# A tuned adaLN-LoRA + int4 FFN kernel: shared zeros and scales in the down stage, a third staging place for units, T3 from a kept copy of c

## What was changed

In the down stage the inter rows are dealt to k pairs in another order (row p of k pair kp is pair of columns p * 10 + kp instead of kp * 128 + p), so that one partition keeps its group of 64 over neighbouring k pairs. Zeros and scales are then laid out in HBM for all partitions and loaded once for two k pairs (a phase); they have two places, and from the third phase of each half of the output only 16 of the 128 rows (64 KB) are loaded again. The two loads of the tail have zeros and scales of their own (dsz_last, 512 KB each). Codes have four places throughout, 24 loads instead of 26, and the steps at which the weights are made are spread over steps -5 to 48 instead of -5 to 40. In the condition stage the units of W have three places to land instead of two, the loads of units and of gate and up weights stand in another order, and T3 is made from an fp32 copy of c, which ScalarE keeps, directly from PSUM instead of from T2. In the FFN stage joins and the sum S1 stand ahead of some weights in VectorE's order.

```diff
-MIXED, FULL = PAIRS, PAIRS + 1
+FULL, MIXED = PAIRS, PAIRS + 1
...
-LOADS = (*((0, kp, (0, 1)) for kp in range(8)), (0, 8, (0,)), (0, 9, (0,)), (0, FULL, (0,)),
-         (0, 8, (1,)), (0, 9, (1,)), (0, MIXED, (1,)),
-         *((1, kp, (0, 1)) for kp in range(PAIRS)), (1, FULL, (0,)), (1, MIXED, (1,)))
-STAGE = (0, 1, 0, 1, 0, 1, 0, 3, 2, 1, 0, 2, 1, 0, *((2, 1, 0) * 4))
-USED_AT = (-5, -4, -3, -2, -1, 1, 3, 5, 7, 9, 11, 13, 15, 17, 19, 21, 23, 25, 27, 29, 31, 33, 35, 37, 39, 40)
-EARLY_LOADS = 9
+LOADS = tuple((mh, *codes) for mh in range(2) for codes in
+              (*((kp, (0, 1)) for kp in range(PAIRS)), (FULL, (0,)), (MIXED, (1,))))
+MH_LOADS = PAIRS + 2
+CODES = (0, 1, 0, 1, 0, 1, *(2, 3, 0, 1) * 5)[:2 * MH_LOADS]
+LAST_SUMS = 14
+OWN = (PAIRS, PAIRS + 1, MH_LOADS + PAIRS, MH_LOADS + PAIRS + 1)
+USED_AT = (-5, -4, -3, -2, -1, 1, 3, 5, 7, 9, 11, 16, 18, 21, 24, 27, 29, 31, 34, 37, 40, 43, 46, 48)
+EARLY_LOADS = 8
+PHASES = PAIRS // 2
+SWITCH = 8
+STILL = P - SWITCH * (PHASES - 1)
...
+def phase_of(i):
+    mh, codes, _ = LOADS[i]
+    return mh * PHASES + codes // 2 if codes < PAIRS else None
+def last_load(phase):
+    return phase // PHASES * MH_LOADS + phase % PHASES * 2 + 1
...
-def build(nc, xT, idx, wT, bias, loraA, loraB, guq, gusz, dq, dsz, hsp, out):
+def build(nc, xT, idx, wT, bias, loraA, loraB, guq, gusz, dq, dsz, dsz_last, hsp, out):
...
+        wx = sb("wx", [P, D], F32, 218 * KB)
...
-            return u if u < 2 else 2 + u % 2
+            return u if u < 2 else 2 + (u - 2) % 3
         def w_raw(u):
             if u < 2:
                 return f(raw[:, u, :])
-            q = 2 * (u % 2)
+            if w_stage(u) == 2:
+                return wx[:, :]
+            q = 2 * (w_stage(u) - 3)
             return zz[:, q:q + 2, :].rearrange("p s n -> p (s n)")
         def w_landed(h, u):
-            return (h + 1) * 16 if u < 2 else (h * (KT - 1) + (u - 2) // 2 + 1) * 16
+            per_half = len(range(w_stage(u), HALF_UNITS, 3)) if u > 1 else 1
+            return (h * per_half + (u - 2) // 3 + 1 if u > 1 else h + 1) * 16
...
-            t = STAGE[i]
-            if t < 2:
-                return raw[:, 0, t * NT:(t + 1) * NT]
-            return (zz[:, 0, :] if t == 2 else kept[:, 0, :]).bitcast(I32)
+            t = CODES[i]
+            return raw[:, 0, t * NT:(t + 1) * NT] if t < 2 else zz[:, (0, 3)[t - 2], :].bitcast(I32)
+        def shared_scales(phase):
+            return f(raw[:, 1, :]) if phase % 2 == 0 else sz[:, :, :, :, :].rearrange("p t z g n -> p (t z g n)")
         def scales_of(i):
-            t = STAGE[i]
-            if t == 0:
-                return f(raw[:, 1, :])
-            if t == 1:
-                return sz[:, :, :, :, :].rearrange("p t z g n -> p (t z g n)")
-            return (zz if t == 2 else kept)[:, 1:3, :].rearrange("p s n -> p (s n)")
+            phase = phase_of(i)
+            return zz[:, 1:3, :].rearrange("p s n -> p (s n)") if phase is None else shared_scales(phase)
...
-            def load_down(i):
+            def load_codes(i):
                 mh, codes, _ = LOADS[i]
                 before = load_before(i)
                 if before is not None:
                     sp.wait_ge(d_scaled, before + 1)
-                sp.dma_start(codes_of(i), dq[mh, codes, :, :]).then_inc(d_in[STAGE[i]], 16)
-                sp.dma_start(scales_of(i), dsz[mh, codes, :, :].unsqueeze(1).broadcast_to([4, P // 4, D]))\
-                    .then_inc(d_in[STAGE[i]], 16)
+                sp.dma_start(codes_of(i), dq[mh, codes, :, :]).then_inc(d_in[CODES[i]], 16)
+            def load_own(n):
+                if n > 0:
+                    sp.wait_ge(d_scaled, OWN[n - 1] + 1)
+                mh, codes, _ = LOADS[OWN[n]]
+                sp.dma_start(scales_of(OWN[n]), dsz_last[mh, codes - PAIRS, :, :]).then_inc(own_in, 16)
+            def load_scales(phase):
+                if phase > 1:
+                    sp.wait_ge(d_scaled, last_load(phase - 2) + 1)
+                mh, at = divmod(phase, PHASES)
+                rows = slice(0, P) if at < 2 else slice(STILL + (at - 2) * SWITCH, STILL + at * SWITCH)
+                sp.dma_start(shared_scales(phase)[rows, :], dsz[mh, at, rows, :]).then_inc(z_in[phase % 2], 16)
...
+                    load_w(h, 2)
                     load_b(h, 0)
                 else:
                     sp.wait_ge(joined, HALVES * PAIRS * 2 + 2)
                     sp.wait_ge(hf_done, event(0, PAIRS, 3))
-                load_w(h, 2)
                 load_w(h, 3)
+                load_w(h, 4)
                 if h > 0:
                     inner_stored(0, KP)
-                    sums_stored(0)
+                    sp.wait_ge(h_sum, KP * 4)
                 load_x(h, 1, 0)
+                sp.wait_ge(u_lo, unit(h, 0, 2) + 1)
+                load_w(h, 5)
                 load_x(h, 1, 1)
                 if h > 0:
                     sp.wait_ge(b_lo, h * 2 * 2 + 2)
-                for t in range(2):
-                    sp.wait_ge(u_lo, unit(h, 0, t) + 1)
-                    load_gate_up(t, t)
+                load_gate_up(0, 0)
+                sp.wait_ge(u_lo, unit(h, 0, 3) + 1)
+                load_w(h, 6)
                 sp.wait_ge(a_lo, h * 2 + 1)
                 load_a(h, 1)
-                sp.wait_ge(u_lo, unit(h, 0, 3))
-                load_w(h, 4)
                 sp.wait_ge(x_lo, h * 8 + 5)
                 load_x(h, 1, 2)
-                sp.wait_ge(u_lo, unit(h, 0, 4))
-                load_w(h, 5)
+                sp.wait_ge(u_lo, unit(h, 0, 4) + 1)
+                load_w(h, 7)
+                load_gate_up(1, 1)
                 sp.wait_ge(x_lo, h * 8 + 6)
                 load_x(h, 1, 3)
                 sp.wait_ge(b_lo, (h * 2 + 1) * 2)
+                if h > 0:
+                    sums_stored(0)
                 load_b(h, 1)
-                for u in range(6, HALF_UNITS):
-                    sp.wait_ge(u_lo, h * HALF_UNITS + u - 1)
+                for u in range(8, HALF_UNITS):
+                    sp.wait_ge(u_lo, h * HALF_UNITS + u - 2)
                     load_w(h, u)
...
+                        load_codes(0)
+                        load_scales(0)
+                        load_codes(1)
+                        load_scales(1)
                 sp.wait_ge(o_lo, (h + 1) * HALF_OPS)
                 if h == 0:
...
                         load_x(1, 0, c)
                     load_b(1, 0)
                 else:
-                    for i in range(2, 7):
-                        load_down(i)
+                    load_codes(2)
+                    load_codes(3)
+                    load_scales(2)
+                    load_codes(4)
+                    load_codes(5)
+                    load_scales(3)
             load_block(LAND)
-            sp.wait_ge(p_mm, last(1, "P3"))
-            load_down(7)
             load_block(LAND + 1)
             sp.wait_ge(hf_done, event(1, PAIRS, 3))
-            load_down(8)
+            load_codes(6)
+            load_codes(7)
+            load_own(0)
...
+                while next_own < len(OWN) and USED_AT[OWN[next_own - 1]] + 9 <= t:
+                    load_own(next_own)
+                    next_own += 1
+                while next_phase < 2 * PHASES and USED_AT[last_load(next_phase - 2)] + 9 <= t:
+                    load_scales(next_phase)
+                    next_phase += 1
                 while next_load < len(LOADS) and USED_AT[load_before(next_load)] + 9 <= t:
-                    load_down(next_load)
+                    load_codes(next_load)
...
+            def keep_c12(h, i):
+                k = i // 2
+                act.wait_ge(c_mm, unit(h, 1, i) + 1)
+                act.wait_ge(x_lo, h * 8 + 8)
+                act.activation(zz[:, 4 + k, :], ps[:, COND_BANKS[i % 4], :], ACT.Identity, bias=bcol[:, k:k + 1])\
+                    .then_inc(c12_kept, 1)
...
-                dve.wait_ge(c_mm, unit(h, 1, i) + 1)
+                dve.wait_ge(c12_kept, h * MB + k + 1)
                 if k > 1:
                     dve.wait_ge(t_made, h * KT + 2 * (k - 2) + 2)
                     dve.wait_ge(c_lo, unit(h, 1, 2 * (k - 2)) + 1)
-                dve.scalar_tensor_tensor(dst, ps[:, COND_BANKS[i % 4], :], bcol[:, k:k + 1], f(t_part(B11, 0, q0, q1)),
-                                         op0=ALU.add, op1=ALU.subtract).then_inc(t_half, 1)
+                dve.tensor_tensor(dst, zz[:, 4 + k, :], f(t_part(B11, 0, q0, q1)), ALU.subtract).then_inc(t_half, 1)
...
-            def make_t3(h, q):
-                dst, t2 = late_raw(T3, q), late_raw(T4, q)
-                q0, q1 = q * D, (q + 1) * D
-                dve.wait_ge(t_made, h * KT + 4 * (q + 1))
-                dve.tensor_tensor(dst, t2, f(t_part(B11, 0, q0, q1)), ALU.subtract).then_inc(late_half, 1)
-                dve.wait_ge(late_half, h * 4 + 2 * q + 1)
-                dve.tensor_tensor(dst, dst, f(t_part(B11, 1, q0, q1)), ALU.subtract).then_inc(late_made, 1)
+            def make_t3(h, i):
```

(154 more changed lines are left out.)

## The program it belongs to

```python
B, T, IN = 8, 256, 1024      # cond: W [1024, 1024], LoRA rank 16, 32 adapter slots, fp32
c = x @ W.T + b + 2.0 * ((x @ A[adapter]) @ Bm[adapter])
# ffn: hidden 1024, inter 2752; codes of 4 bits, two to an int32; zero and scale per 64 inputs
def dequantize(Wq, scale, zero):
    w = stack([Wq >> 4 & 15, Wq & 15], -1).reshape(out, 2 * half)
    return (w.reshape(out, -1, 64) - zero[:, :, None]) * scale[:, :, None]
g, u = c @ Wg.T, c @ Wu.T
h = silu(g) * u
return x + h @ Wd.T
```

## Where the time went without the edit

| | us |
|---|---|
| median of three (lowest to highest) | 1572.59 (1567.32 to 1575.51) |
| profiled execution, its own time | 1573.51 |
| its span | 1571.6 |
| TensorE matmuls busy | 1484.5 (94%) |
| VectorE busy | 1122.9 (71%) |
| ScalarE busy | 532.9 (34%) |

### Profiler output for the unedited kernel

How to read it: one execution, slowest core, us unless ns; L and a number is a source line. 1 busy time by engine, 2 the same in 40 slices (tenths; PEclk the granted TensorE clock), 3 DMA queues, 4 the chain that set the end, 5 groups by cost and what they waited for, 6 DMA issues and landing times.

```text
span 1571.6 us, 16979 instructions
## 1 busy us (share of the span) xinstructions
PE 1484.5 (94%) x6454; PEld 1218.3 (78%) x6454; DVE 1122.9 (71%) x1337; ACT 532.9 (34%) x781; POOL 1.4 (0%) x6
## 2 busy tenths in 40 slices
PE   6999999999999988999999999998777789999998
PEld 5788778888888877877888888887666668888887
DVE  3668998888887456799888888876557664446442
ACT  3434333333333333333333333332222135334331
POOL 0000000000000000000000000000000000000000
PEclk8999999999999999999999999999888999999999
DMA  7530222222223363203222222335565553334553
GB/s 199 143 121 1 74 96 98 89 87 88 87 89 109 128 215 96 88 21 120 88 87 88 87 88 87 121 99 174 164 196 164 188 180 100 95 98 150 168 186 114
DMA packets 77320, 183.56 MB, mean 117 GB/s; under 512 B 8376, under 2 KB 9400, under 8 KB 76216
## 3 DMA queue, kind: packets, MB, share of 16 engines
q1 hardware_dynamic: 53048, 134.77, 28.5%
q10 hardware_dynamic: 24192, 47.72, 8.2%
HBM read 133.70 MB, written 48.76 MB: 116 GB/s over the span
## 4 chain that ended last, share of the span: by engine, by line
PE 41%; DMA 8%; DVE 2%; SPq 1%; issue 0%; ACT 0%; DVEq 0%; ACTq 0%
PE ps L1470 7%; PE ps L1471 7%; PE ps L1472 7%; PE ps L1595 6%; PE ps L1596 6%; PE ps L1597 6%; DMA raw<-dsz 5%; DMA land<-hsp 4%; SPq L402 0%; DVE Wr L918 0%; DVE wd L1196 0%; SPq L401 0%; SPq L410 0%; DVE wd L1198 0%; DVE T L918 0%
## 5 line engine op out<-in xcount | busy, mean ns | idle before, releaser
L1470 PE MATMUL ps<-T,Wr 128*128 128x512 f32 x1208 | 472.1, 391 | 10.5 <-DVE zz L1147 6.5
L1471 PE MATMUL ps<-T,Wr 128*128 128x512 f32 x1208 | 471.1, 390 | 0.0
L1472 PE MATMUL ps<-T,Wr 128*128 128x512 f32 x1208 | 470.9, 390 | 0.0
L1595 PE MATMUL ps<-Wr,T 128*128 128x512 f32 x616 | 249.1, 404 | 43.0 <-DVE Wr L918 43.0
L1470 PEld LDWEIGHTS ps<-T,Wr 128*128 128x128 f32 x1208 | 227.5, 188 | 60.1 <-issue 7.9
L1471 PEld LDWEIGHTS ps<-T,Wr 128*128 128x128 f32 x1208 | 227.6, 188 | 47.1
L1472 PEld LDWEIGHTS ps<-T,Wr 128*128 128x128 f32 x1208 | 227.4, 188 | 47.2
L1596 PE MATMUL ps<-Wr,T 128*128 128x512 f32 x616 | 246.9, 401 | 0.0
L1597 PE MATMUL ps<-Wr,T 128*128 128x512 f32 x616 | 246.1, 400 | 0.0
L561 ACT ACTIVATE Wr<-buf 128x1024 fp32r<-128x1024 f32 (+1 forms) x157 | 159.2, 1019 | 209.9 <-PE ps L1472 162.5
L918 DVE TENSOR_TENSOR Wr<-land,Wr 128x512 fp32r<-128x512 f32 x154 | 105.7, 690 | 169.0 <-ACT Wr L561 168.8
(11 more groups left out here) (109 smaller groups left out, 1110.3 us busy)
## 6 DMA issues: line engine op xcount, KB each, us to landing
land<-hsp SPq DMA_DIRECT2D x154, 256.0 KB, 2.8
raw<-guq SPq DMA_DIRECT2D x44, 512.0 KB, 4.0
hsp<-t2f ACTq DMA_DIRECT2D x88, 256.0 KB, 4.3
hsp<-zz ACTq DMA_DIRECT2D x66, 256.0 KB, 2.7
zz<-wT SPq DMA_DIRECT2D x28, 512.0 KB, 3.7
sz<-gusz SPq DMA_DIRECT2D x44, 256.0 KB, 4.5
outgo<-xT SPq DMA_DIRECT2D x8, 1024.0 KB, 5.1
outT<-outgo ACTq DMA_DIRECT2D x14, 512.0 KB, 4.1
```

What stands on the lines that cost most here:

```text
L1470: pe.matmul(o, wh, th, start=(first and k == 0), stop=False, skip_group_check=True)
L1471: pe.matmul(o, wh, tl, start=False, stop=False, skip_group_check=True)
L1472: i = pe.matmul(o, wl, th, start=False, stop=(k == MB - 1), skip_group_check=True)
L1595: pe.matmul(ps[:, bank, :], wh, th, start=first, stop=False, skip_group_check=True)
```

## Forecast, written ahead of the run

TensorE was taken to bound most of the kernel, but loads at 174 GB/s the first 200 us of the down stage. 1572.6 - 46 (down stage) - 5 (condition stages) = about 1522 us, range 1505 to 1546 us.

## Timing with the edit

Change in run time: -6.4%.

| | before | after |
|---|---|---|
| median, us | 1569.97 of 4 runs | 1470.56 of 4 runs |
| lowest to highest, us | 1567.32 to 1575.51 | 1469.82 to 1470.87 |
| ratio after / before, 95% interval | | 0.9362 [0.9332, 0.9392] |

The change takes away 99 us.

The account below looks back on a forecast made before the run.

Parts of the forecast that it names:

- 46 us in the down stage: First 200 us of the down stage: fewer bytes save 52 us, less 6 us for VectorE, so 46 us gained.
- a queue that is full: Down stage's first 200 us: loads take 17 to 18 us because about 3 MB are under way at 174 GB/s.
- its own rule: Down stage's first 200 us: remaining bytes (25.7 MB) at an unchanged 174 GB/s set the time, 148 us.
- The floor of 148 us: Down stage's first stretch: the remaining 25.7 MB at 174 GB/s take 148 us, 14 us above TensorE's need.
- the 6 us given back: Down stage: VectorE's 127 us of fixed-order work fit tightly into 148 us, so 6 us of gain were taken off.
- The 66.5 us counted as lost: Down stage's first 200 us: 594 matmuls need 133.5 us; 66.5 us go to waits (43.0 us) and a lower clock.
- 5 us over both condition stages: Condition stages: the third landing place shortens TensorE's waits for units, 5 us over both.
- T3 and the joins worth nothing measurable: T3 and the joins were counted as gaining nothing measurable, beside 5 us for the condition stages.
- The rival of the prediction: VectorE's order keeps the down stretch at 200 us, weights cost some 4 us per half's turn: about 1580 us; slower 0.04.

## Afterwards

### Why the prediction was wrong

The kernel went from 1569.97 to 1470.56 us. The direction was forecast, with 51 us instead of 99: 46 us in the down stage, where the first six runs gained 65.8 us, and 5 us in the condition stages, where the first units gained 20.0 us; the 16.8 us gained at the turn into the FFN stage were not in the sum.

**The main cause.** The zeros and scales were broadcast from four rows in HBM, and while such loads were under way often only four packets were moving (for 41% of the down stage's loading). With that one thing changed in the kernel before (the same bytes stored 128 rows deep and loaded row by row; same places, same order) it took 1507.74 us, against 1573.94 us for the kernel before beside it, and the first six runs of the down stage took 181.0 us instead of 245.3; the full change reaches 179.5. So the layout alone is enough for 64.3 of the 65.8 us that the down stage gains, and sharing zeros and scales between two k pairs, the fourth place for codes and the wider spread of steps add 1.5 us to it. What sharing would have given with loads that keep four packets moving was not run. It is the number of rows and not the repeated reading of a row: the first six runs took 245.3 us with 4 rows, 215.4 with 8, 184.2 with 16 (each row read eight times) and 181.0 with 128. The trace does not name the engine of a packet; that the four, eight or sixteen packets are as many DMA engines is inferred from their count (exactly four for 41% of the time with 4 rows, exactly eight for 25% with 8) and from an estimate of the busy time of the busiest engines (192 us for a stretch of 184 with 4 rows, 152 for 150 with 8). The Trainium skill, in "DMA: Bandwidth & Descriptors", section "Why a DMA increments its semaphore by 16 and not by 1", says that a copy runs on the largest number of engines up to 16 that divides the slowest dimension of both of its access patterns; the counts of four and eight packets agree.

**The step that failed: "a queue that is full" at 174 GB/s.** The prediction took 174 GB/s, the rate in the first 200 us of the down stage, for what the transfers can do and divided the bytes by it. With the bytes unchanged and the rows spread, the transfers ran at 257 GB/s. A hint was there: the DMA engines were busy for only 0.57 of the time in the stretch that waited for them, on average over sixteen; with 16 rows they were busy for 0.92. A mean of 0.57 can hide four that are busy nearly all the time. That fewer bytes pointed the right way was in part luck: with the rows spread, everything else that the change does in the down stage was worth 1.5 us, and the loads that it removes were those that kept four packets moving. The bytes were also counted for a longer time than the stretch: the prediction took 24 loads of zeros and scales out of the 200 us, but 20 of the 26 were issued in them and six before. With 20, its own rule would have left some 28 MB, about 159 us instead of 148, and forecast a smaller gain.

**The floor of 148 us and the 6 us given back.** The prediction let the remaining bytes set the stretch's time, 14 us above the 133.5 us that TensorE needs for its matmuls, and took off 6 us of the gain because VectorE's work would fit only tightly. The stretch took 134 us, TensorE's own time. The 66.5 us counted as lost (43.0 idle, the rest by the lower clock) were right, and all of it came back: the granted clock, which went to and fro between 2.4 and 1.2 GHz (0.89 on average) while TensorE kept stopping, is 1.00 when it does not stop, so the time lost by the clock went with the stops. VectorE did not get in the way: it had 120 us of work in 134 us, and 124 in 134 with the new rows alone.

**"5 us over both condition stages" was mis-sized.** The first eight units gained 5.5 us in the first stage and 14.5 us in the second. With the condition stages' loading alone put back the kernel took 1489.35 us, 19 us more. The prediction counted a part of the 10.8 us that TensorE waited in the second stage. The waits for units' low parts in both stages were larger, and hardly any of them is left (0.3 us):

```profile
PE ps L1442 <- DVE Wr L918: 16.3, 7, 5.4
```

The clock took more beside them: in the worst 40 us of the second stage it was 0.88 before, and it is 1.00 throughout that stage after.

```profile
580.00:620.00 40.00, 34.21 (x148) 28.13 (x149) 29.40 (x30) 13.30 (x17) 0.00 (x0) 0.88 0.44 119
```

**"T3 and the joins worth nothing measurable" failed.** T3 made from the kept copy of c and the earlier joins were put at nothing, without a reason. The last units of the condition stage and the first two pairs of the FFN stage gained 16.8 us over both halves. The waits were in the trace of before, on the joins and on the next pair's first operand, 10.5 us together:

```profile
PE ps L1470 <- DVE zz L1147: 6.5, 2, 3.2
PE ps L1470 <- DVE Wr L918: 4.0, 2, 2.0
```

With the condition stages' loading put back these parts did not change, so the gain belongs to the joins' order and T3, with the sum S1 and the weights that moved along with them. How it divides is open: with the order of the joins undone these parts took 4.1 us longer and the kernel 1474.55 us, with T3 undone 4.1 us and 1474.42, so each alone leaves most of the gain in place. VectorE was busy for 42.5 of 43 us in the second pair before, and for 36.2 of 38 after; that either part is enough because it gives VectorE room is argued, not shown.

**The rival of the prediction** was that VectorE's order, not the transfers, holds the stretch at 200 us and that weights put ahead of the last T operands hold TensorE at each half's turn, 1580 us together. The stretch took 134 us with VectorE's work hardly less, and TensorE waits for nothing at the second turn after the change.

### What to carry to other kernels

Before dividing bytes by a measured rate, ask what kept that rate: a low mean busy share of the DMA engines (0.57 here) beside consumers that wait for loads can mean that few engines work, and the packets in flight say how many. Look at the outermost dimension of a broadcast load; rows that stand in HBM as often as they are needed (here 512 KB for a load instead of 16 KB) can be cheaper than the broadcast that saves them (here by 66 us). And on an engine that is the bound everywhere else, add up the time of each part against its number of matmuls: that shows all the slack, of idle time and clock together, where a list of single waits shows a part.

### What the runs showed of the hardware that was not expected

- A 4 KB packet took longer with 8 or 16 rows in HBM that are read again and again than with 4 such rows or with 128 distinct ones: median 0.16 us with 4 rows (each read 32 times) and with 128, 0.25 us with 8 rows read 16 times each, 0.27 us with 16 rows read 8 times each. The 16-row kernel kept its DMA engines busy for 0.92 of the stretch at 253 GB/s, the 128-row kernel for 0.75 at 257 GB/s. Why is open.
- One slow kind of load delays other loads in its queue: land<-hsp, 256 KB, took 15.8 us from issue to landing beside the four-row loads, 4.5 us beside the same bytes in 128 rows.
